# First layer: four hidden buffers, later angle products, an earlier kernel spectrum, and scores copied ahead of the turned probabilities

## The diff under test

The diff has five parts. GpSimd's four angle products go from steps 0 to 3 to steps 2 to 5, and the first waits for the third count of `state_dve`, which VectorE gives after its reduction at step 1. ScalarE copies the scores of tile i + 1 in step r = 0, before the turned probabilities of tile i - 2, and not in step r = 1. The hidden values of the feed-forward part get four buffers (in the room of `angle`) in place of two; PE does all four up products before the first down product, and ScalarE the four Gelus in one step. The first part of the kernel's spectrum is computed at the end of step 19, before the next scores, and the other three one step earlier than before. GpSimd's addition of the skip goes ahead of `modulate` within step 18.

```diff
--- before.py
+++ after.py
@@ -2596,6 +2596,7 @@
         mag, cmag = angle, cang
         over = coarse[:].rearrange("p d c -> p (d c)").rearrange("p (k n) -> p k n", k=4)
         hidden_last = fine[:].rearrange("p d b -> p (d b)")[:, 0:4 * BLOCK].rearrange("p (k n) -> p k n", k=4)
+        hidden4 = angle[:].rearrange("p d b -> p (d b)")[:, 0:4 * BLOCK].rearrange("p (k n) -> p k n", k=4)
         znT_last = over[:, 2, :]
         ms, half_ms = cang[:, 0, 0:J], cang[:, 1, 0:J]
         bits, guess = two_n[:, 0:J], two_n[:, J:2 * J]
@@ -2774,7 +2775,7 @@
                     pe.wait_ge(hid_ready, n + 1)
                     if c == 0:
                         pe.wait_ge(scaled_done, b + 1)
-                    pe.matmul(ps[:, ACC, :], w2[:, c, :], hidden[:, n % 2, :], start=(c == 0), stop=(c == 3)).then_inc(a_ready, 1)
+                    pe.matmul(ps[:, ACC, :], w2[:, c, :], hidden4[:, c, :], start=(c == 0), stop=(c == 3)).then_inc(a_ready, 1)
 
                 def turn_y(b):
                     pe.wait_ge(y_kept, b + 1)
@@ -2848,6 +2849,8 @@
                             turn_prob(i - 2)
                     if r == 1 and 0 <= i - 2 < TILES:
                         film(i - 2)
+                    if g == 19:
+                        kernel_spectrum(0)
                     if r == 3 and 0 <= i - 2 < TILES:
                         forward(i - 2)
                     if 1 <= g <= 2:
@@ -2860,8 +2863,8 @@
                                       stop=True).then_inc(v_ready, 1)
                     if 13 <= g <= 16:
                         kernel_group(g - 13)
-                    if 20 <= g <= 23:
-                        kernel_spectrum(g - 20)
+                    if 20 <= g <= 22:
+                        kernel_spectrum(g - 19)
                     b = blocks_at(g, 29)
                     if b is not None:
                         turn_y(b)
@@ -2879,10 +2882,10 @@
                         up(4 * b + 1)
                     b = blocks_at(g, 26)
                     if b is not None:
+                        up(4 * b + 2)
+                        up(4 * b + 3)
                         down(4 * b)
-                        up(4 * b + 2)
                         down(4 * b + 1)
-                        up(4 * b + 3)
                     b = blocks_at(g, 27)
                     if b is not None:
                         down(4 * b + 2)
@@ -2902,10 +2905,10 @@
                 n = 4 * (LAST - 1)
                 up(n)
                 up(n + 1)
+                up(n + 2)
+                up(n + 3)
                 down(n)
-                up(n + 2)
                 down(n + 1)
-                up(n + 3)
                 down(n + 2)
                 down(n + 3)
                 turn_normed(LAST)
@@ -2994,10 +2997,10 @@
 
                 def gelu(n):
                     act.wait_ge(h_ready, n + 1)
-                    if n >= 2:
-                        act.wait_ge(a_ready, n - 1)
                     c = n % 4
-                    nc.scalar.activation(hidden[:, n % 2, :], ps[:, ODD if c % 2 else EVEN, :], ACT.Gelu,
+                    if n >= 4:
+                        act.wait_ge(a_ready, n - 3)
+                    nc.scalar.activation(hidden4[:, c, :], ps[:, ODD if c % 2 else EVEN, :], ACT.Gelu,
                                          bias=m.col("b1")[:, c:c + 1]).then_inc(hid_ready, 1)
 
                 def keep_normed(b):
@@ -3053,17 +3056,15 @@
                     if r == 0:
                         if 0 <= i - 1 < TILES:
                             weigh_rest(i - 1)
+                        keep_scores(i + 1)
                         if 0 <= i - 2 < TILES:
                             keep_turned(i - 2)
-                    if r == 1:
-                        keep_scores(i + 1)
                     if r == 2 and 0 <= i - 2 < TILES:
                         keep_film(i - 2)
-                    for offset in (26, 27):
-                        b = blocks_at(g, offset)
-                        if b is not None:
-                            gelu(4 * b + 2 * (offset - 26))
-                            gelu(4 * b + 2 * (offset - 26) + 1)
+                    b = blocks_at(g, 26)
+                    if b is not None:
+                        for c in range(4):
+                            gelu(4 * b + c)
                     if r == 3 and i < TILES:
                         weigh_all(i)
                     if 1 <= g <= 2:
@@ -3499,12 +3500,19 @@
                             pool.wait_ge(scaled_done, b + 1)
                             pool.tensor_tensor(z[:, b % 2], z[:, b % 2], scaled[:], ALU.add).then_inc(z_done, 1)
                         mask(i + 1)
+                        if g == 18:
+                            pool.wait_ge(kg_kept, 13)
+                            pool.wait_ge(skip_in, 16)
+                            pool.tensor_tensor(kernT[0:1, 0, :], kernT[0:1, 0, :], skip, ALU.add).then_inc(skip_added, 1)
                         if 0 <= i - 2 < TILES:
                             modulate(i - 2)
                     if r == 3 and 0 <= i - 1 < TILES:
                         average(i - 1)
-                    if g <= 3:
-                        pool.tensor_tensor(angle[:, chunk(g), :], across(turns[:, chunk(g)], FINE), along(fine_l, CHUNK),
+                    if 2 <= g <= 5:
+                        k = g - 2
+                        if k == 0:
+                            pool.wait_ge(state_dve, 3)
+                        pool.tensor_tensor(angle[:, chunk(k), :], across(turns[:, chunk(k)], FINE), along(fine_l, CHUNK),
                                            ALU.mult).then_inc(state_pool, 1)
                     if g == 5:
                         pool.wait_ge(den_inverted, 1)
@@ -3518,10 +3526,6 @@
                         pool.wait_ge(c2_ready, 1)
                         pool.wait_ge(state_act, 5)
                         pool.tensor_tensor(csin[:], csin[:], across(c2, COARSE), ALU.mult).then_inc(csin_scaled, 1)
-                    if g == 18:
-                        pool.wait_ge(kg_kept, 13)
-                        pool.wait_ge(skip_in, 16)
-                        pool.tensor_tensor(kernT[0:1, 0, :], kernT[0:1, 0, :], skip, ALU.add).then_inc(skip_added, 1)
                     if 12 <= g <= 15:
                         pool.wait_ge(state_act, 12)
                         k = g - 12
```

## The computation

```python
x = x + jnp.tanh(g_xattn[0]) * _L0_xattn_ref(_layernorm(x, axis=-1), ctx_768, ...)
# inside it, the convolution (s4d) and the sizes:
B, T, DT, G, DV = (16, 64, 128, 72, 96)
H, DH = (4, 32)
HID = 4 * DT
N_STATE = 64
K_TOP = 32
dtA = dt[:, None] * A
dC = C * (jnp.exp(dtA) - 1.0) / A
powers = jnp.exp(dtA[:, :, None] * jnp.arange(L))
K = 2.0 * jnp.einsum('dn,dnl->dl', dC, powers).real
Kf = jnp.fft.rfft(K, n=n, axis=-1)
xf = jnp.fft.rfft(x, n=n, axis=1)
y = jnp.fft.irfft(xf * Kf.T[None], n=n, axis=1)[:, :L]
return y + x * D_skip
```

## Where the time went without the edit

| what | value |
|---|---|
| median of 3 runs | 1817.25 us (1811.45 to 1821.81) |
| profiled execution | 1818.52 us, span 1816.7 us |
| PE busy over the span | 1646.0 us (91%) |
| VectorE busy over the span | 1210.5 us (67%) |
| ScalarE busy over the span | 944.1 us (52%) |
| GpSimd busy over the span | 481.8 us (27%) |
| VectorE busy from 40 to 240 us | 173.5 us of 200 |
| PE busy from 40 to 240 us | 142.4 us of 200 |
| PE busy from 520 to 560 us | 39.9 us of 40 |

### Its profile

How to read it: one execution, slowest core, us unless ns; L and a number is a source line. 1 busy time by engine, 2 the same in 40 slices (tenths; PEclk the granted TensorE clock), 3 DMA queues, 4 the chain that set the end, 5 groups by cost and what they waited for, 6 DMA issues and landing times. The chain is left out here.

```text
span 1816.7 us, 26376 instructions
## 1 busy us (share of the span) xinstructions
PE 1646.0 (91%) x8531; PEld 1232.6 (68%) x8531; DVE 1210.5 (67%) x3350; ACT 944.1 (52%) x2288; POOL 481.8 (27%) x457
## 2 busy tenths in 40 slices
PE   5288895899799998999989999998999999989998
PEld 3176663677566665899976666665798899856564
DVE  6978857668366635378757666666878877655553
ACT  4745653555444444465644334223677677655443
POOL 4577661210100000044442000000554555410000
PEclk9579997899999999999999999999999999999999
DMA  3000000000777892000238538470000000021111
GB/s 113 1 2 1 1 1 17 31 1 1 185 148 155 151 162 65 6 2 1 50 122 157 117 80 158 84 168 3 25 1 1 25 1 1 1 93 47 36 43 39
DMA packets 56036, 104.30 MB, mean 57 GB/s; under 512 B 7249, under 2 KB 11322, under 8 KB 55899
## 3 DMA queue, kind: packets, MB, share of 16 engines
q1 hardware_dynamic: 54794, 101.37, 25.4%
q10 hardware_dynamic: 1104, 1.24, 0.3%
HBM read 100.42 MB, written 2.16 MB: 56 GB/s over the span
## 5 line engine op out<-in xcount | busy, mean ns | idle before, releaser
L775 PE MATMUL L_ffn_ps_acc<-L_ffn_hidden,L_ffn_down 128*128 128x512 f32 x640 | 325.7, 593 | 1.4 <-DVE L_ffn_hidden L905 1.1
L1724 POOL TENSOR_TENSOR room<-room,L_xattn_share 128x616 f32<-128x616 f32 x128 | 155.3, 1214 | 135.3 <-DVE L_xattn_share L1665 133.8
L838 ACT ACTIVATE L_ffn_middle<-L_ffn_ps_h 128x512 f32<-128x512 f32 x132 | 77.8, 598 | 164.6 <-PE L_ffn_ps_h L267 159.4
L265 PE MATMUL L_ffn_ps_h<-L_ffn_x_high,L_ffn_up_high 128*128 128x512 f32 x224 | 152.7, 682 | 5.3 <-POOL L_ffn_up_low L703 5.3
L912 DVE TENSOR_TENSOR L_ffn_hidden<-L_ffn_middle,L_ffn_share 128x512 f32<-128x512 f32 x128 | 88.9, 709 | 97.6 <-ACT L_ffn_middle L845 78.5
L896 DVE TENSOR_TENSOR L_ffn_gated<-L_ffn_middle,L_ffn_ps_h 128x512 f32<-128x512 f32 x132 | 90.5, 686 | 93.0 <-ACT L_ffn_middle L838 47.4
L265 PE MATMUL L_ffn_ps_h<-L_ffn_x_high_odd,L_ffn_up_high 128*128 128x512 f32 x224 | 152.3, 680 | 0.0
L775 PEld LDWEIGHTS L_ffn_ps_acc<-L_ffn_hidden,L_ffn_down 128*128 128x128 f32 x640 | 118.2, 189 | 32.6 <-issue 5.9
L1657 DVE TENSOR_REDUCE L_xattn_less<-L_xattn_ps_s 128x1 f32<-128x616 f32 x128 | 102.2, 798 | 46.9 <-PE L_xattn_ps_s L267 46.5
L833 ACT ACTIVATE L_ffn_hidden<-L_ffn_middle 128x512 f32<-128x512 f32 x136 | 84.2, 629 | 94.2 <-PE L_ffn_ps_acc L775 49.5
L265 PE MATMUL L_xattn_ps_s<-L_xattn_keys_T_high,L_xattn_x_high 128*128 128x308 f32 x384 | 124.5, 324 | 6.3 <-DVE L_xattn_x_low L1651 2.6
(11 more groups left out here) (582 smaller groups left out, 4194.7 us busy)
## 6 DMA issues: line engine op xcount, KB each, us to landing
L_ffn_share<-L_ffn_shares SPq DMA_DIRECT2D x64, 512.0 KB, 11.6
L_ffn_share_rest<-L_ffn_shares SPq DMA_DIRECT2D x64, 512.0 KB, 15.9
L_ffn_share<-L_ffn_shares SPq DMA_DIRECT2D x32, 256.0 KB, 3.5
room<-L_ffn_ups SPq DMA_DIRECT2D x15, 512.0 KB, 6.3
L_ffn_down<-L_ffn_downs SPq DMA_DIRECT2D x6, 512.0 KB, 10.3
L_ffn_down<-L_ffn_downs SPq DMA_DIRECT2D x8, 256.0 KB, 6.4
l_cos<-dft_cos SPq DMA_DIRECT2D x1, 1024.0 KB, 5.4
l_sin<-dft_sin SPq DMA_DIRECT2D x1, 1024.0 KB, 7.7
```

What stands on the lines that cost most here:

```text
L265: pe.matmul(out, w_high, x_high, start=True, stop=False)
L775: pe.matmul(ps_acc[:], down(c), hidden[:, n % HIDDEN, :], start=(c == 0), stop=(c == N - 1 and kind != "gelu")).then_inc(hid_used, 1)
L1724: pool.tensor_tensor(scaled[:, n % 2, :], prob[:, n % 2, :], share[:, n % 4, :].to_broadcast([PART, UNIT]), ALU.mult).then_inc(scaled_read ...
```

## Timing with the edit

The kernel now needs 0.57% less time.

The changed kernel takes 1805.18 us (median of 20 runs, 1799.79 to 1814.56) against 1815.85 us of the kernel before (20 runs beside them): 10.67 us less. The ratio is 0.9943, 95% interval 0.993 to 0.9955. The profiled execution has a span of 1803.3 us.

The account below looks back on a forecast made before the run. VectorE was taken to bound the first layer's loop and PE the layers after; 7 (angle products) + 4 (buffers) + 0 to 2 (scores copy), about 11 us off 1817.25, gave 1806 us, range 1798 to 1814.

Parts of the forecast that it names:

- That VectorE sets the first layer, and that what it gains there reaches the end: First layer's 64-round loop: VectorE sets its time, PE bounds the layers after, so VectorE's gain reaches the end nearly whole.
- Angle products, 7 us: VectorE's 2,048-element tensor_scalar in the first layer: with GpSimd's products delayed, it falls from 10.00 us, saving 7 us.
- other gains would return the cost of the late fourth product: Fourth angle product, a round later: VectorE may wait about 2 us for it, which other small gains there roughly return.
- the forecast of 1.5 us and the mask's 1.4: VectorE's delayed-product reduction: about 1.5 us for the instruction, plus some 1.4 for the mask GpSimd still does beside it.
- Four hidden buffers, 4 to 5 us: Feed-forward blocks: ScalarE's weights finish 2 us earlier, VectorE's 4.06 us reciprocal wait halves; 4 to 5 us over three places.
- a third gain: Tail after the loop: the halved reciprocal wait counted once more, besides two loop blocks, within the buffers' 4 to 5 us.
- Early copy of the scores, 0 to 2 us: VectorE's 3.07 us mask wait shortens by about 2, which may be lost in the 5.01 us side-product wait.
- the strongest way to a slower kernel: ScalarE, waiting for next scores, delays film and forward transform 1.5 us in 16 tiles: 24 against 11, 1830 us; slower 0.05.
- Earlier spectrum, 0 us or a loss: VectorE's 5.01 us side-product wait: none comes back, as side products stand behind turned probabilities; 2 us gained before may vanish.

## Looking back

### Why the prediction was right in its sum and wrong in its terms

The forecast was 1806 us, 11 us less; measured were 1805.18 and 10.67 less, and the layer by itself 11.22 us shorter. The main cause is two parts of the change: the angle products that no longer run beside VectorE's reduction, and the earlier spectrum of the convolution's kernel (with its skip added earlier). With these two alone the kernel took 1803.73 us, 0.9942 [0.9926, 0.9958] of the kernel before, which is all of the change's 0.9943, and the first layer took 264.11 - 255.20 = 8.91 us less from VectorE's first search to its last addition (this stretch is the layer time below). The gain shows where these parts act: behind the reduction, at the reciprocal of tile 0, VectorE was 5.59 us ahead of the kernel before, and at its last product with the spectrum 11.78 us ahead, against 5.59 and 11.93 in the changed kernel. With the angle products undone in the changed kernel it took 1807.94 us (0.9965 [0.9951, 0.9978]), with the spectrum undone 1811.28 (0.9979 [0.9966, 0.9992]). The four hidden buffers add 2.08 us of layer time to the 8.91, and the early copy of the scores 0.23; these two come from single profiles, in which PE's clock makes differences of that size, and in the times of the whole kernel neither shows.

**That VectorE sets the first layer, and that what it gains there reaches the end: right in the main.** The layer's last addition came 10.17 us earlier in the profile, and the medians differ by 10.67. With the angle products put back, the 5.58 us that were lost by tile 0 were 5.82 at the layer's end. But VectorE doesn't set every step: where it waits for PE, as for the turned y, a gain ahead of the wait was paid back in it.

**Angle products, 7 us: right in mechanism, a little too large.** The step was that GpSimd's products beside it hold up VectorE's reduction. VectorE's tensor_scalar of 2,048 elements went from 10.00 to 2.54 us. With the products put back beside it, it took 10.00 us again and the layer 5.82 us more. The reduction itself gained 7.46 us; what is missing lies in the sentence that other gains would return the cost of the late fourth product. They didn't: VectorE's pair of instructions on the third product ran beside GpSimd's next subtraction, its fourth product and the products behind that, and took 1.79 and 2.97 us where the same two had taken 0.74 and 1.36; the pair behind it won back 0.80, and the lead fell from 7.46 to 5.59 us. The cost was not the wait that was forecast, but slower instructions.

The trace agrees with the Trainium skill, page "SBUF — State Buffer", section "Who interferes with whom": a tensor_scalar can need ports that it shares with GpSimd, and whoever comes first keeps the other out for a whole instruction. The section doesn't say who comes next when a run of instructions stands behind the first. Here VectorE did not get in after GpSimd's first product, at about 42.7 us. GpSimd's timeline before, up to the last two products, which ended at 49.80:

```profile
40.81 1.90 POOL L3507 TENSOR_TENSOR l_angle<-l_znT,l_consts 128x1024 f32<-128x1024 f32 x1
...
42.68 0.19 POOL L3409 TENSOR_TENSOR l_less<-l_top,l_flat 128x4 f32<-128x4 f32 x1
...
42.83 1.90 POOL L3507 TENSOR_TENSOR l_angle<-l_znT,l_consts 128x1024 f32<-128x1024 f32 x1
...
44.70 1.36 POOL L3403 TENSOR_TENSOR l_score<-l_score,l_masked 128x616 f32<-128x616 f32 x1
```

Six GpSimd instructions followed one another without a gap, and VectorE's, begun at 40.88, ended 1.08 us after the last of them. In the changed kernel GpSimd's run beside it was one small instruction and the mask, up to 43.38, and VectorE's instruction, begun at 41.93, ended at 44.47, 1.09 us after it. So in both it lasted as long as GpSimd's run and about 1.1 us more, and the forecast of 1.5 us and the mask's 1.4 was near.

**Four hidden buffers, 4 to 5 us: wrong as a gain on the kernel before.** The step was that earlier Gelus let ScalarE's weights finish 2 us earlier, so that VectorE's wait of 4.06 us at the reciprocal of their sums halves, counted in full. It did fall, to 1.84 us in the first block, but VectorE's next wait, for the block's output y that PE turns, rose from 2.42 to 4.14, because that comes from PE, which had no less to do. PE's timeline, from the first up product of the block to the product that turns y, before

```profile
185.24 1.88 PE L2769 MATMUL l_ps<-l_znT,l_w 128*128 128x512 f32 x4
...
199.66 0.60 PE L2782 MATMUL l_ps<-ident,l_y 128*128 128x128 f32 x4
```

and after

```profile
174.99 1.88 PE L2770 MATMUL l_ps<-l_znT,l_w 128*128 128x512 f32 x4
...
189.42 0.60 PE L2783 MATMUL l_ps<-ident,l_y 128*128 128x128 f32 x4
```

is 14.42 and 14.43 us from start to start. In the tail, where a third gain was counted, the wait for the turned y went from 5.56 to 5.37. Without the early copy of the scores the buffers were worth 2.08 us. That undoing them in the changed kernel costs 3.93 us (1807.87 us for the kernel, 0.9962 [0.995, 0.9974]) doesn't save the step: 1.85 of it, by single profiles, goes with the early copy, whose harm the buffers seem to ward off.

**Early copy of the scores, 0 to 2 us: right, at the low end.** The wait for one mask was 2.13 us shorter in the changed kernel, and the next wait of VectorE took them back: with the copy put back the layer was 0.23 us longer and the kernel took 1802.47 us. With two buffers the layer took 1.62 us more with the early copy than with the late one. There the copy stands ahead of the turned probabilities on a ScalarE that is late: PE waited 1.05 and 1.86 us for them at two tiles, where with the late copy it waited 0.47 us and not at all. That is the mechanism that was named as the strongest way to a slower kernel; it acted in a few tiles, not in 16. That these waits make up the 1.62 us is argued, not shown: with the late copy another tile had a wait of 1.49 us.

**Earlier spectrum, 0 us or a loss: wrong.** The step was that ScalarE's side products stand behind the turned probabilities, wherever the spectrum is, so that nothing of VectorE's wait of 5.01 us for them comes back. They stood behind PE's spectrum too. ScalarE's timeline before shows it:

```profile
127.21 0.38 ACT L2960 ACTIVATE l_probT<-l_ps 77x256 f32<-77x256 f32 x1 [4.87 <-PE l_ps L2709]
128.99 0.37 ACT L3102 ACTIVATE l_ccos<-l_ps,l_turn 128x128 f32<-128x128 f32 x1 [1.41 <-PE l_ps L2821]
```

ScalarE copied the turned probabilities and then waited another 1.41 us for PE's spectrum; that is the row to read, and its releaser was PE and not the copy before it. In the changed kernel PE does the first part from 113.76 to 115.71 us, in a gap in which it had waited 1.90 us for u, and ScalarE goes on at once. With the spectrum back in its old steps the 1.41 us were there again, and waits of 2.88 and 2.23 us for later parts; VectorE's last product with the spectrum came 5.21 us later, and the layer took 8.25 us more. The larger part is order and a smaller part PE's clock: with the gap filled by an unused copy of the first part, which kept the clock up there, 3.07 of the 8.25 us came back, by single profiles, and the kernel still took 1810.84 us, 0.9971 [0.9958, 0.9984].

So the sum was right by luck: two overcounted terms (the buffers by 2 us or more, the angle products by 1.2) stood against one that was missed. Undone one at a time, the four parts cost 5.82, 3.93, 8.25 and 0.23 us, 18.23 together, where the whole change brought 11.22: what one undoing costs is not a part's share. The buffers and the copy protect each other, as far as single profiles show it, and PE's clock, which fell in more places in some of these runs, adds to the costs. How much the earlier spectrum brings by itself on the kernel before was not tried; in the kernel with the two parts alone the lead grew by 6.19 us from the reciprocal of tile 0 to the last product with the spectrum, and 2.87 of the 11.78 were lost again by the layer's end.

### What to carry to other kernels

Look for single instructions that take much longer than the same kind at half the size, and see which engine was busy from start to end beside them; moving that work to a later place gave 7.46 us back here, less 1.87 for what it disturbed there. A wait that a change shortens is worth what is left of it at the next point where another engine sets the time, so follow the first engine to that point before it is counted. When a line waits for several things, take the releaser that the trace names last and not the one that the program order suggests, and test parts in pairs, since undoing one part of several can cost more than it brings by itself.

### What was not expected of the hardware

PE's granted clock fell in a stretch where it had been at full speed. Before, PE waited 1.90 us for u ahead of the forward transform at 120.22, and the window view shows the clock at half, 1.2 of 2.4 GHz, for the next 6 us (columns: stretch, length, busy time and count of PE, PEld, VectorE, ScalarE, GpSimd, granted clock, DMA share, GB/s):

```profile
114.00:118.00 4.00, 4.00 (x71) 2.81 (x69) 0.93 (x6) 3.07 (x10) 1.58 (x3) 1.00 0.00 0
...
120.00:122.00 2.00, 1.78 (x8) 1.78 (x9) 2.00 (x14) 2.00 (x11) 1.92 (x4) 0.50 0.00 0
...
124.00:126.00 2.00, 2.00 (x5) 0.97 (x5) 0.27 (x2) 0.00 (x0) 1.92 (x5) 0.50 0.00 0
```

After, the early spectrum fills that gap, and the same transform and the scores behind it run at full clock:

```profile
116.00:118.00 2.00, 2.00 (x17) 1.91 (x18) 1.40 (x10) 1.95 (x10) 1.91 (x2) 1.00 0.00 0
...
118.00:120.00 2.00, 2.00 (x16) 1.61 (x15) 0.18 (x1) 0.83 (x2) 1.92 (x4) 1.00 0.04 8
```

The same transform took 3.77 us before (120.22 to 123.99) and 2.05 us after (115.83 to 117.88). But the fall isn't sure: in other tiles and runs a wait of 1.90 us ahead of the transform was followed now by the full clock and now by the half. In the run with two hidden buffers, PE's timeline has both:

```profile
205.32 2.07 PE L2734 MATMUL l_ps<-l_u,l_cos 128*128 128x128 f32 x8 [1.90 <-POOL l_u L3439]
...
216.59 1.16 PE L2734 MATMUL l_ps<-l_u,l_cos 128*128 128x128 f32 x8 [1.90 <-POOL l_u L3439]
```

After equal waits the same eight matmuls took 2.07 and 1.16 us. What decides between them these runs don't show, and it makes the layer time of a single profile uncertain by a microsecond or two, an estimate from the 1.72 us between 3.77 and 2.05. From the third tile on, the 14 transforms together took 35.9 us on PE before and 31.7 after, 35.9 with the spectrum put back and 32.5 with the unused copy added to that, 33.9 with the angle products put back; in the four cases of buffers and copy they took 33.5 and 32.5 (late copy, two and four buffers), 32.6 and 31.7 (early copy). So up to 4.2 of the layer's 11.22 us, and about 1 us of each gain of the four buffers, may have come by the clock, as far as VectorE waited for these transforms.
